# Fourier transform of the residual beside L1's norm, with L1's hidden values added in the spectrum

**Trace summary.** How to read it: one execution, slowest core, us unless ns; L and a number is a source line. 1 busy time by engine, 2 the same in 40 slices (tenths; PEclk the granted TensorE clock), 3 DMA queues, 4 the chain that set the end, 5 groups by cost and what they waited for, 6 DMA issues and landing times.

```text
span 126.1 us, 3404 instructions; the slowest of 8 cores (123.6 to 126.1 us)
## 1 busy us (share of the span) xinstructions
PE 117.3 (93%) x1324; PEld 95.8 (76%) x1324; DVE 69.2 (55%) x190; ACT 74.5 (59%) x232; POOL 39.8 (32%) x106
## 2 busy tenths in 40 slices
PE   6999998499999989998999999999979999999991
PEld 6988985377677869996668898898656776878991
DVE  5655371978886490037710764337797977392001
ACT  4187295198984557362626216738779987538330
POOL 8699603115251049206800003380013552000000
PEclk9999999779999999999999999999999999999999
DMA  3638439910009980129800000000000000000001
GB/s 96 107 42 141 107 31 221 222 39 0 0 5 126 258 191 16 26 23 255 221 0 0 0 5 0 0 5 0 3 0 8 0 5 0 5 0 0 0 0 62
DMA packets 6691, 6.99 MB, mean 55 GB/s; under 512 B 722, under 2 KB 5714, under 8 KB 6676
## 3 DMA queue, kind: packets, MB, share of 16 engines
q1 hardware_dynamic: 6532, 6.69, 25.6%
q10 hardware_dynamic: 144, 0.10, 0.2%
HBM read 6.59 MB, written 0.20 MB: 54 GB/s over the span
## 4 chain that ended last, share of the span: by engine, by line
PE 62%; DVE 11%; DMA 7%; ACT 6%; SPq 6%; issue 4%; POOL 1%; ACTq 0%; DVEq 0%; POOLq 0%
PE ps L698 9%; PE ps L565 8%; DMA vectors_along_channels<-in_along 7%; SPq L194 6%; PE ps L691 6%; PE ps L528 5%; PE ps L189 4%; ACT probs L921 4%; PE ps L590 4%; PE ps L503 3%; PE ps L625 2%; PE ps L454 2%; PE ps L545 2%; DVE L_ln_stats L220 2%; PE ps L1090 2%
## 5 line engine op out<-in xcount | busy, mean ns | idle before, releaser
L921 ACT ACTIVATE probs<-ps,neg_max 112x196 f32<-112x196 f32 (+1 forms) x64 | 26.5, 443 | 4.2 <-DVE neg_max L760 4.2
L189 PE MATMUL ps<-idle_operand 128*128 128x128 f32 x130 | 19.7, 303 | 1.0 <-DVE idle_operand L1245 1.0
L189 PEld LDWEIGHTS ps<-idle_operand 128*128 128x128 f32 x130 | 18.2, 215 | 1.7 <-DVE idle_operand L1245 1.0
L565 PE MATMUL ps<-constants_and_vectors,probs 112*98 112x112 f32 (+1 forms) x128 | 17.6, 277 | 1.0 <-DVE probsT L374 0.5
L760 DVE TENSOR_REDUCE neg_max<-ps 112x2 f32<-112x392 f32 (+1 forms) x32 | 16.7, 558 | 2.3 <-PE ps L528 1.8
L565 PEld LDWEIGHTS ps<-constants_and_vectors,probs 112*98 112x98 f32 (+1 forms) x128 | 12.7, 132 | 5.6 <-issue 3.7
L921 ACT ACTIVATION_READ_ACCUMULATOR probs<-ps,neg_max 112x1 f32 (+1 forms) x64 | 14.4, 224 | 0.0
L528 PE MATMUL ps<-k_pair,q_pair 64*112 64x196 f32 x96 | 11.3, 362 | 2.4 <-DVE q_pair L724 2.4
L199 ACT ACT_TABLE_LOAD x9 | 11.5, 1283 | 1.3 <-PEq L1325 1.1
L698 PE MATMUL ps<-xnT,L_w 96*128 96x256 f32 x48 | 11.9, 383 | 0.2
L528 PEld LDWEIGHTS ps<-k_pair,q_pair 64*112 64x112 f32 x96 | 7.9, 182 | 5.0 <-DVE q_pair L724 3.4
(11 more groups left out here) (113 smaller groups left out, 190.4 us busy)
## 6 DMA issues: line engine op xcount, KB each, us to landing
L_w<-in_L_conv_mlp_w SPq DMA_DIRECT2D x4, 576.0 KB, 8.8
k_pair<-in_key_onehot SPq DMA_DIRECT2D x6, 98.0 KB, 3.2
L_w_proj<-in_L_proj SPq DMA_DIRECT2D x2, 288.0 KB, 6.6
L_rel_pos<-in_L_rel_pos SPq DMA_DIRECT2D x16, 24.5 KB, 2.6
L_w_qkv<-in_L_qkv SPq DMA_DIRECT2D x2, 192.0 KB
vectors_along_channels<-in_along SPq DMA_DIRECT2D x1, 384.0 KB, 6.7
L_w_qkv<-in_L_qkv SPq DMA_DIRECT2D x2, 144.0 KB, 3.1
dft<-in_dft SPq DMA_DIRECT2D x1, 288.0 KB, 7.2
```

The costliest lines, as they stand in the source:

```text
L189: nc.tensor.matmul(ps[:, bank, 0:128], idle[:, :], idle[:, :], start=True, stop=True)
L565: mm = nc.tensor.transpose(PT[u][:, at:at + q], probs[0:q, u % RING, t, HALF * k:HALF * k + HALF], start[0:q, 0:q])
L921: ex = nc.scalar.activation(probs[0:rows, u % RING, t, :], S[s_bank(u)][0:rows, t, :], ACT.Exp, bias=neg_max[0:rows, u % RING, t:t + 1], a ...
```

**Old kernel.**

| what | value |
|---|---|
| time before, median of 2 runs | 127.61 us (126.78 to 128.43) |
| the profiled execution's own time | 127.87 us |
| its span on the slowest core (core 0) | 126.1 us |
| spans of the eight cores | 123.6 to 126.1 us |
| TensorE busy | 117.3 us (93%) |
| VectorE, ScalarE busy | 69.2 us (55%), 74.5 us (59%) |
| TensorE's share of the chain that ended last | 62% |

**Reference program.**

```python
def L1(x, W1, b1, W2, b2, gamma, beta):          # W1: 192x12, W2: 12x192
    hid = layernorm(x, gamma, beta) @ W1 + b1
    hid = hid * sigmoid(1.702 * hid)
    return x + (hid @ W2 + b2)

def L2(x, w1, b1, w2, b2):                       # 8 blocks of 24 channels, complex weights
    xf = rfft2(x, axes=(1, 2), norm='ortho')     # 16x9 modes
    o1 = relu(compl_mul_add_act(xf, w1, b1))
    o2 = softshrink(compl_mul_add_act(o1, w2, b2), 0.01)
    return irfft2(o2, s=(16, 16), norm='ortho') + x
```

**Patch.** L2's forward transform is linear, so it is taken in two parts. TensorE transforms `x_res` as L0 left it, in place of the idle products while L1's norm runs, and leaves the two sums open in PSUM. L1's hidden product is turned round: tokens lie on 128 partitions, 12 hidden values along the row, with a row of ones in the normalised input for b1. The gated values get a column of ones for b2 and are transformed by themselves (13 rows by 288); VectorE saves this small spectrum and a product with W2 adds it to the open sums. The hidden values are also transposed, and a product with W2 puts L1's output into the PSUM banks in which the inverse transform then goes on summing. The two additions of b2 and the two of L1's output to `x_res` are gone. The diff, cut to its core:

```diff
-ALONG = ("L0_v_b", "L3_v_b", "L0_mlp_b2", "L1_b2", "L3_mlp_b2")
+ALONG = ("L0_v_b", "L3_v_b", "L0_mlp_b2", "L3_mlp_b2")
...
@@ -963,70 +963,84 @@
 
         def bottleneck():
 
-            weights = sb("L1_weights", [CH, 2 * HID + C])
+            weights = sb("L1_weights", [CH + 1, 2 * HID + C])
             w1 = weights[:, 0:2 * HID].rearrange("p (k n) -> p k n", k=2)
-            w2 = weights[0:HID, 2 * HID:]
-            b1, out_bias = constants("L1_b1", HID), along_channels("L1_b2")
-            scaled_b1 = sb("L1_scaled_b1", [HID, 1])
-            hid = sb("L1_hid", [HID, 2, TOK])
+
+            w2 = weights[0:HID + 1, 2 * HID:]
+            hid = sb("L1_hid", [128, TILES, HID + 1])
+            gate = sb("L1_gate", [128, TILES, HID])
+            hidT = sb("L1_hid_T", [HID + 1, TOK])
+            hid_spec = sb("L1_hid_spectrum", [HID + 1, 2 * MODES])
             loaded = sem("L1_loaded")
             loads = [(weights[:, :], a["L1_weights"])]
             N = Norm("L1_ln", 2, EPS["L1"], "L1_gamma", "L1_beta", (6, 7, 0, 1))
-            scaled, h_product, sigmoid_done = sem("L1_bias_scaled"), sem("L1_h_product"), sem("L1_sigmoid_done")
-            gated, biased = sem("L1_gated"), sem("L1_bias_added")
-            y_product, y_added = sem("L1_y_product"), sem("L1_y_added")
-            H_BANK, Y_BANKS, IDLE_BANK = 2, (0, 1), 3
+            h_product, sigmoid_done, gated = sem("L1_h_product"), sem("L1_sigmoid_done"), sem("L1_gated")
+            g_product, g_saved = sem("L1_hid_spectrum_product"), sem("L1_hid_spectrum_saved")
+            hid_turned, hidT_saved = sem("L1_hid_turned"), sem("L1_hid_T_saved")
+            H_BANK, G_BANK, HT_BANK = 4, 5, 0
+            hidden = ps[:, H_BANK, 0:TILES * HID].rearrange("p (t n) -> p t n", t=TILES)
 
             def pool_part(pool):
                 for t in range(TILES):
                     N.rstd_pool(pool, t)
 
-            def pe_part(pe):
-                keep_warm(7, IDLE_BANK)
-                for t in range(TILES):
-                    N.transposes_pe(pe, t)
-                keep_warm(2, IDLE_BANK)
+            def pe_part(pe, spectrum_of_x, dft):
+                spectrum_of_x(pe, 0)
+                spectrum_of_x(pe, 1, [0])
+                N.transposes_pe(pe, 0)
+                spectrum_of_x(pe, 1, [1])
+                N.transposes_pe(pe, 1)
+                keep_warm(2, G_BANK)
                 N.wait_saved(pe)
                 pe.wait_ge(loaded, 16 * len(loads))
-                for k in range(2):
-                    mm = nc.tensor.matmul(ps[0:HID, H_BANK, 0:TOK], w1[:, k, :], xnT[0:CH, k, :], start=k == 0, stop=k == 1)
+                for t in range(TILES):
+                    for k in range(2):
+                        mm = nc.tensor.matmul(hidden[:, t, :], xnT[0:CH + 1 - k, k, 128 * t:128 * t + 128],
+                                              w1[0:CH + 1 - k, k, :], start=k == 0, stop=k == 1, skip_group_check=True)
                 mm.then_inc(h_product, 1)
-                keep_warm(4, IDLE_BANK)
+                keep_warm(2, G_BANK)
                 pe.wait_ge(gated, 1)
                 for t in range(TILES):
-                    nc.tensor.matmul(ps[:, Y_BANKS[t], 0:C], hid[:, 1, 128 * t:128 * t + 128], w2,
-                                     start=True, stop=True).then_inc(y_product, 1)
+                    mm = nc.tensor.matmul(ps[0:HID + 1, G_BANK, 0:2 * MODES], hid[:, t, :], dft[:, t, :],
+                                          start=t == 0, stop=t == TILES - 1)
+                mm.then_inc(g_product, 1)
+                for t in range(TILES):
+                    mm = nc.tensor.transpose(ps[0:HID + 1, HT_BANK, 128 * t:128 * t + 128], hid[:, t, :], ident)
+                mm.then_inc(hid_turned, 1)
 
             def act_part(act):
-                nc.scalar.mul(scaled_b1[:, :], b1, SWISH).then_inc(scaled, 1)
                 load_table(ACT.Sigmoid, 5)
                 N.save_act(act)
-                act.wait_ge(scaled, 1)
                 act.wait_ge(h_product, 1)
-                nc.scalar.activation(hid[:, 0, :], ps[0:HID, H_BANK, 0:TOK], ACT.Sigmoid, bias=scaled_b1[:, :], scale=SWISH
-                                     ).then_inc(sigmoid_done, 1)
+                nc.scalar.activation(gate[:, :, :], hidden, ACT.Sigmoid, scale=SWISH).then_inc(sigmoid_done, 1)
                 load_table(ACT.Sqrt, 6)
 
             def dve_part(dve):
                 for t in range(TILES):
                     N.normalise_dve(dve, t)
                 N.save_dve(dve)
-                dve.wait_ge(along_loaded[1], 16)
-                for t in range(TILES):
-                    nc.vector.tensor_tensor(x_res[:, t, :], x_res[:, t, :], out_bias, ALU.add).then_inc(biased, 1)
+                nc.vector.memset(hid[:, :, HID:HID + 1], 1.0)
                 dve.wait_ge(sigmoid_done, 1)
-                nc.vector.scalar_tensor_tensor(hid[:, 1, :], ps[0:HID, H_BANK, 0:TOK], b1, hid[:, 0, :],
-                                               ALU.add, ALU.mult).then_inc(gated, 1)
-                for t in range(TILES):
-                    dve.wait_ge(y_product, t + 1)
-                    dve.wait_ge(biased, t + 1)
-                    nc.vector.tensor_tensor(x_res[:, t, :], x_res[:, t, :], ps[:, Y_BANKS[t], 0:C], ALU.add
-                                            ).then_inc(y_added, 1)
+                nc.vector.tensor_tensor(hid[:, :, 0:HID], hidden, gate[:, :, :], ALU.mult).then_inc(gated, 1)
+                dve.wait_ge(g_product, 1)
+                nc.vector.tensor_copy(hid_spec[:, :], ps[0:HID + 1, G_BANK, 0:2 * MODES]).then_inc(g_saved, 1)
+                dve.wait_ge(hid_turned, 1)
+                nc.vector.tensor_copy(hidT[:, :], ps[0:HID + 1, HT_BANK, 0:TOK]).then_inc(hidT_saved, 1)
+
+            def add_to_spectrum(pe, c, dst):
+                pe.wait_ge(g_saved, 1)
+                return nc.tensor.matmul(dst, w2[:, c * CH:(c + 1) * CH], hid_spec[:, :], start=False, stop=True,
+                                        skip_group_check=True)
+
+            def add_to_image(pe, t, dst):
+                pe.wait_ge(hidT_saved, 1)
+                return nc.tensor.matmul(dst, hidT[:, 128 * t:128 * t + 128], w2, start=True, stop=False,
+                                        skip_group_check=True)
 
             return dict(N=N, pool=pool_part, pe=pe_part, act=act_part, dve=dve_part, weights=(loads, loaded),
-                        y_added=y_added)
-
-        def fourier(y_before):
+                        add_to_spectrum=add_to_spectrum, add_to_image=add_to_image)
+
+        def fourier(x_ready, add_to_spectrum, add_to_image):
 
             dft = sb("dft", [128, 2, 2 * MODES])
             idft = sb("idft", [MH, 3, TOK])
@@ -1060,16 +1074,17 @@
                                         fw[:, :, :, 1, :].rearrange("p n c o -> p (n c) o"), -1.0, None, ALU.mult
                                         ).then_inc(negated, 1)
 
+            def spectrum_of_x(pe, t, parts=(0, 1)):
+                pe.wait_ge(loaded, 16 * len(loads))
+                pe.wait_ge(x_ready, t + 1)
+                for c in parts:
+                    nc.tensor.matmul(ps[0:CH, F_BANKS[c], 0:2 * MODES], x_res[:, t, c * CH:(c + 1) * CH], dft[:, t, :],
+                                     start=t == 0, stop=False, skip_group_check=True)
+
             def pe_part(pe):
-                pe.wait_ge(loaded, 16 * len(loads))
                 pe.wait_ge(negated, 1)
-                keep_warm(1, IDLE_BANK)
-                pe.wait_ge(y_before, TILES)
                 for c in range(2):
-                    for t in range(TILES):
-                        mm = nc.tensor.matmul(ps[0:CH, F_BANKS[c], 0:2 * MODES], x_res[:, t, c * CH:(c + 1) * CH],
-                                              dft[:, t, :], start=t == 0, stop=t == TILES - 1)
-                    mm.then_inc(f_mm, 1)
+                    add_to_spectrum(pe, c, ps[0:CH, F_BANKS[c], 0:2 * MODES]).then_inc(f_mm, 1)
                 for c in range(2):
                     pe.wait_ge(f_ev, c + 1)
                     mix(ps[0:CH, M1_BANKS[c], 0:2 * MODES], 0, c, spec[:, c, :]).then_inc(m1, 1)
@@ -1077,7 +1092,12 @@
                     pe.wait_ge(r1, 2 * c + 2)
                     mix(ps[0:CH, M2_BANKS[c], 0:2 * MODES], 1, c, spec1[:, c, :]).then_inc(m2, 1)
                 for c in range(2):
-                    keep_warm(3, IDLE_BANK)
+                    if c == 0:
+                        pe.wait_ge(f_ev, 2)
+                        for t in range(TILES):
+                            add_to_image(pe, t, ps[:, Y_BANKS[t], 0:C])
+                    else:
+                        keep_warm(3, IDLE_BANK)
                     pe.wait_ge(shr, c + 1)
                     for k in range(3):
                         mm = nc.tensor.transpose(ps[0:MH, T_BANKS[c], k * CH:(k + 1) * CH],
@@ -1088,7 +1108,7 @@
                 for t in range(TILES):
                     for k in range(3):
```

(16 more changed lines are left out.)

**Forecast.** The chain of short steps from hidden product to first spectrum copy was taken to bound L1 and L2: 4.32 us for 4.82, leaving about 0.3 to 0.5 us gain of 127.6 after allowances; time put at 126.8 us, between 125.7 and 127.9.

**Effect.** New time over old: 0.9948, so faster.

The kernel takes 126.10 us after the change (median of 41 runs) against 126.73 us before it (median of 40 runs). The ratio is 0.9948, with a 95% interval of 0.9929 to 0.9968. That is 0.66 us of 126.73 (0.41 to 0.90): a small gain, clear of the noise and far from 2%.

What follows compares the result with a forecast made beforehand.

Steps and rivals of the forecast that it cites:

- a new chain of nearly the same length: Between L1's hidden product and the first spectrum copy: 4.32 us in place of 4.82, 0.50 less.
- the small spectrum with its hand-over: After the gate: four passes over 288 columns, 1.09 us, then about 0.22 us until the next engine starts.
- the two gate steps: L1's sigmoid and gate on 24 values a partition instead of 256: 0.25 us each in place of 0.47.
- The step that failed: Ahead of the first spectrum copy: only four of the large transform's eight passes, 1.09 us, counted as on the way.
- a transform pass that delays the second tile's transposes: Beside L1's norm: x's transform passes may take some 0.1 us off the gain.
- the four passes of the image product: Ahead of L2's second transposes, in place of three idle products: may take 0.1 us off the gain.
- the forecast's sum: Chain up to the first spectrum copy: 0.50 us less, with the allowances about 0.3 to 0.5 us of 127.6.
- The strongest way to a slower kernel: TensorE waits for the small spectrum's copy, then gets a lower clock: about 1.5 us more, 128.7 us; slower by over 2%: 0.03.

**Why the prediction was right, and where its sum was off.**

**The main cause.** The change takes the transform of x, eight TensorE passes, off the way from L1's gate to L2's mixing and does them where TensorE multiplied an idle operand while VectorE, GpSimd and ScalarE worked on the norm. The stretch of L1 and L2, from L0's first addition to the residual to L2's second one, took 18.79 us before the change and 18.05 us after it. With that transform alone put back behind the gate it took 19.64 us: keeping it off the path is worth 1.59 us. The rest of the change, above all the transform of the hidden values by itself (the small spectrum) with its copy and the product that adds it, costs more than it saves: with x's transform put back just ahead of that adding product, the stretch was 0.85 us longer than before the change. What is left is the gain of 0.74 us in the trace; by the ratio of the device times, 0.9948, it is 0.66 us (0.41 to 0.90).

**Why it is so small.** The forecast put a new chain of nearly the same length in the old one's place, and that is what the trace shows. Before, from the start of L1's hidden product to ScalarE's first copy of the spectrum took 4.82 us. Now it takes 4.12 us: 1.10 to the sigmoid, 0.46 for sigmoid and gate with their hand-overs, 1.18 for the small spectrum, 0.60 for its copy out and 0.78 for the product that adds it. The forecast had 4.32; it set 1.31 us for the small spectrum with its hand-over, as long as four passes of the large transform had taken up to their copy (1.18 measured; why it is shorter wasn't tried), and 0.25 us each for the two gate steps (0.19 and 0.18 measured).

**The step that failed.** The forecast counted only the first channel half of x's transform, four passes of 1.09 us, as standing on the path, because only they came ahead of the first spectrum copy; it put the second half at nothing. But TensorE took its products in their order: before the change it began to mix only when the second half was through, 0.71 us after that copy had begun, although the copy took 0.40 us. Now the mixing begins after 0.45 us. This 0.26 us was missing from the sum. With the second half alone put back behind the first adding product, the first copy stayed where it was, 4.12 us after the hidden product, and the mixing still began 1.18 us later (1.63 us after the copy's start). The sum should have ended at the first mixing product and not at the copy: 5.53 us before, 4.57 us after.

**What was taken off.** The forecast allowed 0.1 us for a transform pass that delays the second tile's transposes in L1's norm. It cost nothing: from L0's first addition to the hidden product took 4.37 us before and after. It allowed another 0.1 us for the four passes of the image product, W2 times the turned hidden values, which it placed ahead of L2's second transposes. They stand ahead of the first ones, where they take 0.91 us in place of 0.83 us of idle products, and the transposes begin 0.18 us later after softshrink (0.23 us instead of 0.05). With the second tile's image product moved to the wait ahead of the second transposes this delay was gone, and the stretch took 17.89 us. So the term was right in kind, its place was misread, and its size was nearly twice what was allowed. With both allowances taken off, the forecast's sum was 0.30 us, 0.44 us short of the 0.74 measured: 0.26 for the missing term, 0.20 for the overestimated chain, 0.10 for the delay that didn't come and 0.03 from the transposes to L2's second addition, less 0.08 for the image passes and 0.07 in the mixing (whose cause wasn't tried).

**The gate steps.** Sigmoid and gate work on 24 values a partition, because tokens and not hidden units now lie on the partitions. With these two steps stretched to 264 values the stretch grew by 0.45 us, exactly as much as they did (0.39 and 0.43 us instead of 0.19 and 0.18). So more than half of the 0.74 us would be lost with long gate steps. They don't carry the gain by themselves, though: with the short steps kept and x's transform put back, the stretch was 0.85 us longer than before. The two losses, 0.45 and 1.59 us, were each measured with the rest of the change in place; they aren't shares that add up to the gain.

**The lower clock.** The strongest way to a slower kernel was that TensorE's wait for the small spectrum's copy brings its clock down, at a price of about 1.5 us. In the profiled execution after the change nothing of it shows: all 40 slices of core 0 stand at full clock, and the stretch is 18.05 or 18.06 us on every core. But the same wait was followed by a fall once in another run: with the gate steps stretched to 264 values, core 0's clock fell to half just as the mixing began, and the stretch took 21.81 us instead of 18.50, while seven cores kept their clock. Three shorter falls, on one or two cores of two other runs and at other places of the stretch, cost 1.56 to 1.68 us each. So the price was of the right size for a short fall, and the long one cost more than twice as much; whether the wait makes a fall more likely isn't shown.

**The time.** The forecast was 126.8 us and the measured median 126.10 us. The 126.8 doesn't follow from the forecast's sum: 0.3 to 0.5 us off the known median of two executions, 127.61 us, gives 127.1 to 127.3 us. It lay beside the faster of the two, 126.78 us, and forty executions before the change have a median of 126.73 us. With that time the sum would have given 126.2 to 126.4 us. So the time came close partly by luck, and the range of 125.7 to 127.9 us, which holds the time before the change too, would have fitted no gain at all as well. What the measurements bear out is the kind of change, a small gain far from 2%, and most of the chain it was summed from.

**What to carry to other kernels.**

Splitting a linear step lets its large part run before the last input is there, but the small part that remains brings a whole chain of its own, product, copy out, product; here 1.59 us hidden left a gain of 0.74 us. Sum such a chain up to the next instruction of the busiest engine and not up to the first copy, since what is queued ahead of it counts too: here 0.26 us. A product put into a wait should end before the wait does: four passes ahead of the first transposes delayed them by 0.18 us; with two of the four moved to the next wait the delay was gone.

**What the runs showed of the hardware.**

The sigmoid took 0.19 us for 24 values a partition and 0.39 us for 264, 0.83 ns a value. Before the change it took 0.47 us for 256 values, longer than the 264 now, with the bias read from a tile of one value a partition; by 0.83 ns a value 256 values would take 0.38 us, which leaves about 0.09 us for the bias. This is an estimate: the two also differ in their partitions, 12 and 128. The Trainium skill, ScalarE: Activation LUTs, section "What ACT_TABLE_LOAD costs", states 0.833 ns a value and about 93 ns for each such operand, and the trace agrees with both. By this estimate, folding b1 into the product by a row of ones saved some 0.09 us of the sigmoid by itself; no run tried it alone.

TensorE's clock fell in single cores while other cores ran the same instructions at full clock. In the run with the split image products, core 2 fell between 68 and 70 us (0.70 on average) and stood at half, 1.2 GHz, from 70 to 72 us; from 66 to 70 us TensorE had been busy for 1.93 of every 2 us. The columns are the stretch, the busy time of TensorE's matmuls and weight loads, of VectorE, ScalarE and GpSimd, the granted clock, the DMA share and GB/s:

```profile
66.00:68.00 2.00, 1.93 (x12) 1.21 (x12) 1.64 (x5) 0.65 (x2) 0.00 (x0) 1.00 0.00 0
68.00:70.00 2.00, 1.93 (x10) 1.74 (x9) 0.45 (x1) 0.00 (x0) 0.00 (x0) 0.70 0.03 8
70.00:72.00 2.00, 2.00 (x8) 2.00 (x7) 0.90 (x3) 0.26 (x1) 0.00 (x0) 0.50 0.00 0
```

The inverse transform took 3.90 us there and 2.22 us on core 3, and the stretch 19.57 us instead of 17.89 (on core 7, which also fell, 19.51). With x's transform put back on the path, core 2 stood at half clock around 59 to 62 us, in the small spectrum's product, and took 21.20 us instead of 19.64. With the wide gate, core 0 fell after the wait for the small spectrum's copy and took 21.81 us instead of 18.50:

```profile
60.00:62.00 2.00, 1.58 (x8) 0.40 (x6) 0.73 (x2) 1.49 (x3) 1.33 (x2) 1.00 0.44 135
62.00:64.00 2.00, 1.65 (x5) 0.95 (x6) 0.48 (x2) 0.79 (x2) 0.00 (x0) 0.87 0.00 0
64.00:66.00 2.00, 2.00 (x7) 1.53 (x6) 0.00 (x0) 0.20 (x1) 0.00 (x0) 0.50 0.00 0
```

What makes one core fall and not its neighbours stays open. After the change 12 of 336 cores (8 in each of 42 executions) had a mean clock below 0.99. The experiments ran at another time, so their counts can't be set beside that one, but beside those of the kernel before in the same session they can: 9 of its 88 cores, four of them in one execution, against 31 of 160 over the four experiments. The kernel after the change didn't run in that session, so whether the change itself makes such falls more frequent stays open too.
